# A GNN and attention layer on one core: masks, second score pair and two maxima one pipeline step earlier, second layer norm and store one step later

## The chip, the cores and the metric

The kernel runs on one core of one Trainium2 chip. The core has TensorE (matmuls, in the profile PE, with its weight loads as PEld), VectorE (DVE), ScalarE (ACT), GpSimd (POOL) and SyncE (SP), which here issues all DMAs. Each engine works through its own instructions in order and waits on semaphores for the others. The metric is the device time of one execution in microseconds (us), as the median over runs.

## The reference

For 128 graphs of 128 nodes with 256 features (x) and a 128x128 matrix each (adj):

```python
H = (adj != 0)                                  # incidence, w = adj's first row
xw = x @ W1.T                                   # hypergraph convolution, 256 -> 512
out = Dinv * (H @ (Binv * (H.T @ xw))) + b1
h = layer_norm(relu(out), gamma, beta)
y = hypergraph_conv(h, adj, W2, b2) + x         # 512 -> 256
x1 = layernorm(x + y)
q, k, v = x1 @ Wq.T + bq, x1 @ Wk.T + bk, x1 @ Wv.T + bv       # 8 heads of 32
scores = (q @ k.T) * 32 ** -0.5 * (adj + adj)   # the mask multiplies
attn = softmax(scores)
out = layernorm(x1 + (attn @ v) @ Wo.T + bo)
```

Inputs and outputs are float32.

## The kernel before

**Groups and steps.** The graphs are worked on in 32 groups of four. A group passes through four stages: *front* (incidence, degrees, the propagator PT, the propagated x in px), *back* (first convolution a0 to a3, relu and its layer norm, second convolution o20 and o21, first layer norm, giving x1), *proj* (x1 transposed in xt, q, k, v) and *attn* (scores, mask, softmax, context, output, second layer norm, store). One pipeline step, an object `Section`, works on four groups at once, one in each stage: front of group n + 1, back of n, proj of n - 1, attn of n - 2. The first three steps and the last three are written out, the 29 between are a hardware loop (`Fori`). Each engine has its own function `emit`, which issues its instructions of a step in an order written out by hand, and `emit_last` for the last step, which holds only attn of group 31.

**Banks.** TensorE writes its tiles into a ring of four PSUM banks in the order of the list `TILES`; a step has 40 tiles. `claim` makes TensorE wait until the tile that stands four places earlier has been read: the table `released` says by which semaphore. For a copy in two halves (px, pr, xt, ct) ScalarE writes the high half, then DVE subtracts it from the bank and so gives the low half (`..._lo`), which releases the bank. pt tiles (the transposed scores) are released by p_all, which the second of ScalarE's two exponentials raises (`exponential` writes p_hi, `exponential_full` writes p_full); GpSimd's `exponentials_low` makes p_lo of both. The tile names: a0 to a3 first convolution; xt0, xt1 x1 transposed; q, k, v; ht incidence transposed; pr0 to pr3 propagated hidden rows; o20, o21 second convolution; s0, s1 shared edges; px0, px1 propagated x; pt00 to pt31 transposed scores (slice 0 to 3, half 0 and 1); c0 to c3 context; ct0, ct1 context transposed; y0, y1 output. "skip" is an empty place.

**Scores.** Four more banks (`scores`) hold one pair of graphs of a group. `score_pair` fills them with pair 0 or pair 1; DVE's `mask_scores` multiplies each of the four slices by adj_mask and writes sm; `row_max` takes the maxima mx; GpSimd's `subtract_max` subtracts them in place; TensorE's `scores_transposed` (pt) transposes sm. Score pair 0 stands at the end of the step in which the group is in proj, score pair 1 near the beginning of the next one, where DVE also does all masks and maxima.

**Layer norms.** `residual_stats`, `residual_variance` (DVE), `residual_rstd` (GpSimd) and `normalise_x1` (ScalarE) are the first one's; `output_stats`, `output_variance`, `output_rstd` and `normalise_out` the second one's, whose result SP's `store` writes out. GpSimd also prepares the residuals: `double_x`, `bias_x`, `row_term` and `residual1` for the first, `residual2` for the second.

**Preparation.** In step 1 weights are prepared among the work of group 0: `weight_products` on TensorE, `row_constants`, `centred_weights` (it ends the second convolution's weights, w2_ready) and `projections_low` on DVE, `projection_halves` on ScalarE.

**Loads.** SP loads x, adj and, a second time, adj as the mask. Its waits are

```python
def load_adj(i):
    sp.wait_ge(ht_ready, i)
def load_x(i):
    sp.wait_ge(px_hi, 2 * i)
    sp.wait_ge(x_doubled, i)
def load_mask(i):
    sp.wait_ge(sm_ready, G * i)
def store(o):
    sp.wait_ge(y_ready, G * o + G)
```

Of the kernel before, what the change touches and what calls it, by code (L numbers as in the profile page):

```python
# [59 lines left out]
class Section:  # L60
# [5 lines left out]
    def __init__(self, front, back, proj, attn, first_use, shift, before):  # L66
        self.front, self.back, self.proj, self.attn = front, back, proj, attn
# [26 lines left out]
def gnn_kernel(nc, x, adj, w1t, w2t, w_proj, b1, vec_cols, vec_rows, out):  # L94
# [11 lines left out]
    with ctx:  # L106
# [141 lines left out]
        def sections(eng, emit, emit_last):  # L248
# [3 lines left out]
            def section(front, back, proj, attn):  # L252
                nonlocal tiles, last
                s = Section(front, back, proj, attn, tiles // RING, tiles % RING, last)
                tiles, last = tiles + len(s.tiles), s.order[-RING:]
                return s

            emit(section(0, None, None, None))
            emit(section(1, 0, None, None))
            emit(section(2, 1, 0, None))  # L260
            steps, uses = GROUPS - 3, len(TILES) // RING
            assert len(TILES) % RING == 0 and [tile for tile, _ in last] == TILES[-RING:]
            with eng.Fori(2, GROUPS - 1) as n:

                last = Section(n, n - 1, n - 2, n - 3, 0, 0, []).order[-RING:]
                emit(Section(n + 1, n, n - 1, n - 2, (n - 2) * uses + tiles // RING, tiles % RING, last))
            tiles += steps * len(TILES)
            last = Section(GROUPS - 1, GROUPS - 2, GROUPS - 3, GROUPS - 4, 0, 0, []).order[-RING:]
            emit(section(None, GROUPS - 1, GROUPS - 2, GROUPS - 3))
            emit(section(None, None, GROUPS - 1, GROUPS - 2))  # L270
            emit_last(section(None, None, None, GROUPS - 1))
# [5 lines left out]
        def _(sp):  # L277
# [37 lines left out]
            load_x(3)  # L315
            with sp.Fori(2, GROUPS - 2) as n:
                load_adj(n + 2)
                load_mask(n - 1)
                load_x(n + 2)
                store(n - 2)  # L320
            load_mask(GROUPS - 3)
            store(GROUPS - 4)
            load_mask(GROUPS - 2)
# [8 lines left out]
        def _(pe):  # L332
# [203 lines left out]
            def emit(s):  # L536
                f, b, p, j = s.front, s.back, s.proj, s.attn
                front, back, proj, attn = (n is not None for n in (f, b, p, j))
                if front:
                    skip_bank(s, f)  # L540
# [834 lines left out]
```

## Time and profile before

| | |
|---|---|
| median of 3 runs | 1376.62 us (1376.28 to 1379.2) |
| the profiled execution | 1379.9 us |
| its span, first to last instruction | 1378.0 us |
| PE busy, mean granted clock | 1323.5 us (96%), 0.980 |
| DVE, ACT, POOL busy | 1109.3, 896.3, 989.8 us |
| steps | 3 + 29 (loop) + 3 |

Busy is time with an instruction under way; matmuls are pipelined and their ends are modelled, so that short gaps between them can be missing from PE's idle time. The granted clock is a share of full speed (2.4 GHz). Starts of instructions are measured from the start of the span.

### The profile page before, as it was taken

How to read it: one execution, taken by the hardware profiler on the slowest of the kernel's cores; microseconds unless marked ns; L12 is line 12 of the kernel's file. 1: busy time of each engine (PE TensorE's matmuls, PEld its weight loads, DVE VectorE, ACT ScalarE, POOL GpSimd, SP SyncE). 2: the span in 40 equal slices, each digit the busy share in tenths (PEclk: the TensorE clock that was granted, in tenths of full speed). 3: DMA queues.
4: the chain of work that ended last, by engine and by line, in shares of the span. 5: the costliest groups of instructions: out<-in, count | busy, mean ns of one | idle time of the engine just before them, and what ended most of it. 6: DMA issues, size and time to landing. Idle time of an engine off the chain costs nothing.

```text
span 1378.0 us, 37442 instructions
## 1 busy us (share of the span) xinstructions
PE 1323.5 (96%) x13207; PEld 1199.2 (87%) x13207; DVE 1109.3 (80%) x2652; ACT 896.3 (65%) x1734; POOL 989.8 (72%) x753
## 2 busy tenths in 40 slices
PE   6699999999999999999999999999999999999965
PEld 5699998989999898999988899989899998989854
DVE  5688888888888888888888888888888888898745
ACT  3366667776666776666777666677666667766543
POOL 3567777777787777777787777777777878777542
PEclk9899999999999999999999999999999999999976
DMA  4001111110110110110011010011111001110000
GB/s 133 22 24 47 30 32 44 46 45 31 46 30 30 46 46 30 46 46 31 30 46 46 30 46 30 30 46 46 39 37 46 30 30 46 46 38 15 24 9 31
DMA packets 70020, 53.30 MB, mean 39 GB/s; under 512 B 2288, under 2 KB 69488, under 8 KB 70000
## 3 DMA queue, kind: packets, MB, share of 16 engines
q1 hardware_dynamic: 70000, 53.03, 12.0%
q8 instruction: 13, 0.21, 0.1%
q14 instruction: 7, 0.06, 0.0%
HBM read 36.25 MB, written 16.78 MB: 38 GB/s over the span
## 4 chain that ended last, share of the span: by engine, by line
PE 94%; DVE 2%; issue 1%; POOL 1%; ACT 1%; DMA 1%; SPq 0%; ACTq 0%; POOLq 0%; DVEq 0%
PE ring L371 54%; PE ring L440 9%; PE ring L504 8%; PE ring L514 6%; PE scores L495 5%; PE ring L422 4%; PE ring L523 3%; PE ring L460 2%; PE ring L406 2%; PE ring L397 1%; POOL sm L1290 1%; DMA p_full<-in_w1t 1%; DVE sm L1036 0%; DVE mx L1043 0%; POOL z_rstd L1226 0%
## 5 line engine op out<-in xcount | busy, mean ns | idle before, releaser
L1290 POOL TENSOR_TENSOR sm<-sm,mx 128x1024 f32<-128x1024 f32 x128 | 244.1, 1908 | 153.0 <-DVE mx L1043 153.0
L1296 POOL TENSOR_TENSOR p_lo<-p_full,p_hi 128x1024 f16<-128x1024 f32 x124 | 265.3, 2151 | 14.0 <-ACT p_full L709 14.0
L703 ACT ACTIVATE p_hi<-ring,p_bias 128x512 f16<-128x512 f32 x256 | 175.3, 698 | 7.3 <-PE ring L504 7.3
L709 ACT ACTIVATE p_full<-ring,p_bias 128x512 f32<-128x512 f32 x256 | 177.6, 710 | 0.0
L643 ACT ACTIVATE px_hi<-ring 128x512 fp32r<-128x512 f32 x64 | 38.3, 598 | 201.1 <-PE ring L422 201.1
L943 DVE TENSOR_TENSOR pr_lo<-ring,pr_hi 128x512 fp32r<-128x512 f32 x128 | 88.4, 691 | 90.9 <-ACT pr_hi L643 85.0
L1036 DVE TENSOR_TENSOR sm<-scores,adj_mask 128x1024 f32<-128x1024 f32 x128 | 155.1, 1218 | 0.0
L1043 DVE TENSOR_REDUCE mx<-sm 128x8 f32<-128x1024 f32 x128 | 154.8, 1211 | 0.0
L504 PE MATMUL ring<-ident,sm 128*128 128x128 f32 x1024 | 146.3, 277 | 5.2 <-POOL sm L1290 5.2
L643 ACT ACTIVATE pr_hi<-ring 128x512 fp32r<-128x512 f32 x128 | 77.3, 605 | 107.2 <-PE ring L440 107.2
L1226 POOL TENSOR_TENSOR z_rstd<-z_var,neg_half 128x2 f32<-128x2 f32 (+1 forms) x96 | 77.8, 810 | 89.3 <-DVE z_var L988 71.7
L504 PEld LDWEIGHTS ring<-ident,sm 128*128 128x128 f32 x1024 | 121.2, 143 | 16.5 <-POOL sm L1290 4.8
L440 PE MATMUL ring<-PTr,r 128*128 128x128 f32 x1024 | 132.0, 277 | 0.0
L440 PEld LDWEIGHTS ring<-PTr,r 128*128 128x128 f32 x1024 | 123.9, 191 | 3.0 <-issue 0.2
L973 DVE SCALAR_TENSOR_TENSOR z<-ring,node_scale,res 128x256 f32<-128x256 f32 x128 | 56.1, 480 | 60.2 <-PE ring L371 60.2
L1284 POOL TENSOR_TENSOR res<-x,b_rows 128x1024 f32<-128x1024 f32 x32 | 76.4, 2386 | 34.0 <-DVE z L998 34.0
L371 PE MATMUL ring<-w_hi,pr_hi 128*128 128x256 f32 x512 | 89.5, 298 | 10.7 <-issue 7.0
L936 DVE SCALAR_TENSOR_TENSOR r<-ring,node_scale,b_rows 128x512 f32<-128x512 f32 x128 | 90.2, 743 | 5.2 <-PE ring L371 5.2
L514 PE MATMUL ring<-v_hi,p_hi 128*128 128x33 f16 x1024 | 86.6, 178 | 5.0 <-issue 3.9
L371 PE MATMUL ring<-w_hi,px_hi 128*128 128x512 f32 x256 | 88.8, 428 | 1.9 <-DVE px_lo L943 1.3
L673 ACT ACTIVATE r<-r 128x512 f32<-128x512 f32 x128 | 78.1, 643 | 14.6 <-DVE r L936 13.9
L514 PEld LDWEIGHTS ring<-v_hi,p_hi 128*128 128x128 f16 x1024 | 80.3, 96 | 7.1 <-issue 4.5
(150 smaller groups left out, 3912.3 us busy)
## 6 DMA issues: line engine op xcount, KB each, us to landing
x_in<-in_x SPq DMA_DIRECT2D x32, 512.0 KB, 3.5
out_dram<-y_out SPq DMA_DIRECT2D x32, 512.0 KB, 2.9
adj_in<-in_adj SPq DMA_DIRECT2D x32, 256.0 KB, 2.9
adj_mask<-in_adj SPq DMA_DIRECT2D x32, 256.0 KB, 3.1
p_full<-in_w_proj SPq DMA_DIRECT2D x1, 1024.0 KB, 11.4
p_full<-in_w1t SPq DMA_DIRECT2D x1, 512.0 KB, 8.0
p_full<-in_w2t SPq DMA_DIRECT2D x1, 512.0 KB, 8.9
b_rows<-in_b SPq DMA_DIRECT2D x1, 256.0 KB, 5.3
```

The lines of the kernel that those rows point to most:

```text
L371: last = mm(dst, a, b, start=(m == 0), stop=(m == len(pairs) - 1))
L440: last = mm(bank[:, t * C:(t + 1) * C], r[:, g, t * C:(t + 1) * C], PTr[:, g, :], start=True, stop=True)
L504: last = nc.tensor.transpose(bank[:, h * C:(h + 1) * C], sm[:, g, h, t, :], ident[:])
L514: last = mm(bank[:, h * (HD + 1):(h + 1) * (HD + 1)], pT[a][:, g, h, :], v[b][:, g, h, :], start=m == 0, stop=m == 2)
L643: return nc.scalar.activation(dst, src, ACT.Copy)
L703: nc.scalar.activation(pT[0][:, g, t * QT:(t + 1) * QT, :].rearrange("p h c -> p (h c)"), bank[:], ACT.Exp, bias=p_bias[:])
L709: nc.scalar.activation(p_full[:, g, t * QT:(t + 1) * QT, :].rearrange("p h c -> p (h c)"), bank[:], ACT.Exp, bias=p_bias[:]).then_inc(p_al ...
L936: V.scalar_tensor_tensor(out=r[:, g, :], in0=bank[:], scalar=node_scale[:, g:g + 1], in1=b1_rows[:], op0=ALU.mult, op1=ALU.add).then_inc(p ...
L1036: V.tensor_tensor(sm[:, g, :, :, :], scores[:, :, g % 2, :, :], adj_mask[:, g, :].unsqueeze(1).unsqueeze(1).broadcast_to([128, QT, DT, C]) ...
L1043: V.tensor_reduce(mx[:, g, :, :], sm[:, g, :, :, :], AX.X, ALU.max).then_inc(mx_ready, 1)
L1290: P.tensor_tensor(sm[:, g, :, :, :], sm[:, g, :, :, :], mx[:, g, :, :].unsqueeze(3).broadcast_to([128, QT, DT, C]), ALU.subtract).then_inc ...
L1296: P.tensor_tensor(pT[1][:, g, :, :], p_full[:, g, :, :], pT[0][:, g, :, :], ALU.subtract).then_inc(p_lo, 1)
```

## The change

A fifth stage, *done*, is added: attn now ends with the output and its residual; the second layer norm (statistics, root, scaling) and the store of a group are emitted in the step after. `score_pair` 1, all four `mask_scores` and `row_max` of slices 0 and 1 move from attn into proj, so into the step before; `row_max` 2 and 3 stay in attn. One more step is written out ahead of the loop (four, then 28 in the loop, then three); their total of 35 stays. All engines have a new order within the step. `mask_scores` gets a wait: the exponentials must have read the slice of the group before. In SP's queue `load_x` now stands ahead of `load_adj`, also before the loop.

```diff
-TILES = ["skip", "a0", "a1", "xt0", "a2", "xt1", "pt00", "pt01", "a3", "q0", "pt10", "pt11", "q1", "k0", "pt20",
-         "c0", "ht", "pt21", "k1", "pr0", "pr1", "pt30", "pr2", "pt31", "o20", "c1", "c2", "c3", "pr3", "ct0", "s0",
-         "s1", "ct1", "o21", "y0", "y1", "px0", "px1", "v0", "v1"]
+TILES = ["a0", "a1", "a2", "xt0", "xt1", "pt00", "a3", "pt01", "q0", "pt10", "q1", "ht", "k0", "k1", "pr0", "pr1",
+         "pt11", "pt20", "c0", "pt21", "pr2", "pt30", "pt31", "o20", "pr3", "c1", "c2", "c3", "o21", "ct0", "ct1",
+         "s0", "s1", "skip", "y0", "y1", "px0", "v0", "px1", "v1"]
...
+            load_x(1)
             load_adj(1)
-            load_x(1)
+            load_x(2)
             load_adj(2)
-            load_x(2)
...
                 dve.wait_ge(mask_loaded, 16 * j + 16)
+                if later(j):
+                    dve.wait_ge(p_all, DT * (G * j - G + g + 1))
...
             def emit_last(s):
-                j = s.attn
-                mask_scores(s, j, 0)
-                mask_scores(s, j, 1)
-                row_max(s, j, 0)
-                row_max(s, j, 1)
-                mask_scores(s, j, 2)
-                mask_scores(s, j, 3)
+                j, o = s.attn, s.done
                 row_max(s, j, 2)
                 row_max(s, j, 3)
+                output_stats(o)
+                output_variance(o)
                 exponentials_low(j, 0)
                 exponentials_low(j, 1)
+                exponentials_low(j, 2)
+                exponentials_low(j, 3)
                 softmax_sums(s, j, 0)
                 context(s, j, 0)
-                exponentials_low(j, 2)
                 softmax_sums(s, j, 1)
                 context(s, j, 1)
-                exponentials_low(j, 3)
```

SP's queue before the loop, from the mask of group 0 on. Before:

```order
L291 DMA adj_mask<-in_adj 128x4x128
L295 DMA adj_in<-in_adj 128x4x128
L300 DMA x_in<-in_x 128x4x256
L295 DMA adj_in<-in_adj 128x4x128
L300 DMA x_in<-in_x 128x4x256
```

The same place in the changed kernel:

```order
L292 DMA adj_mask<-in_adj 128x4x128
L301 DMA x_in<-in_x 128x4x256
L296 DMA adj_in<-in_adj 128x4x128
L301 DMA x_in<-in_x 128x4x256
L296 DMA adj_in<-in_adj 128x4x128
```

adj of group 1 now stands behind x of group 1.

ScalarE at the end of a step in the loop (PT is the propagator, x the result x1). Before:

```order
L643 ACTIVATE ct_hi<-ring 128x512
L639 REGISTER_ALU
L643 ACTIVATE px_hi<-ring 128x512 x2
L639 REGISTER_ALU
L643 ACTIVATE v_hi<-ring 128x16x32 x2
L714 REGISTER_ALU
L718 ACTIVATE x<-z,z_shift,z_rstd 128x256 x4
L722 REGISTER_ALU
L723 ISA
L725 ACTIVATE y_out<-z,z_shift,z_rstd 128x256 x4
```

and in the changed kernel:

```order
L728 ACTIVATE y_out<-z,z_shift,z_rstd 128x256 x4
L642 REGISTER_ALU
L646 ACTIVATE v_hi<-ring 128x16x32
L646 ACTIVATE px_hi<-ring 128x512
L642 REGISTER_ALU
L646 ACTIVATE px_hi<-ring 128x512
L646 ACTIVATE v_hi<-ring 128x16x32
L717 REGISTER_ALU
L721 ACTIVATE x<-z,z_shift,z_rstd 128x256 x4
```

The scaling of the output went ahead of the values (it is now of the group before), and px_hi of pair 0 behind v_hi of pair 0.

DVE in the last step, from the low halves of the last values on. Before:

```order
L1028 TENSOR_TENSOR v_lo<-ring,v_hi 128x16x32 x2
L1036 TENSOR_TENSOR sm<-scores,adj_mask 128x1024 x2
L1043 TENSOR_REDUCE mx<-sm 128x8 x2
L1036 TENSOR_TENSOR sm<-scores,adj_mask 128x1024 x2
L1043 TENSOR_REDUCE mx<-sm 128x8 x2
L1022 TENSOR_TENSOR p_lo<-p_full,p_hi 128x1024 x2
L1049 RECIPROCAL rinv<-ring 128x8
L1055 TENSOR_TENSOR cx<-ring,rinv 128x256
L1022 TENSOR_TENSOR p_lo<-p_full,p_hi 128x1024
```

and in the changed kernel:

```order
L1032 TENSOR_TENSOR v_lo<-ring,v_hi 128x16x32 x2
L1049 TENSOR_REDUCE mx<-sm 128x8 x2
L1008 BN_STATS z_stats<-z 128x6 x4
L1014 BN_AGGR z_mv<-z_stats 128x2 x4
L1016 TENSOR_REDUCE z_var<-z_mv 128x4
L1017 TENSOR_REDUCE z_neg<-z_mv 128x4
L1026 TENSOR_TENSOR p_lo<-p_full,p_hi 128x1024 x4
L1055 RECIPROCAL rinv<-ring 128x8
L1061 TENSOR_TENSOR cx<-ring,rinv 128x256
```

The masks and two maxima are gone from it, the statistics of group 30 have come in, and all four p_lo stand ahead of the first sum.

## Rows read from the trace of the kernel before

**Rows 1.** The page, busy time of each engine (share of the span) and its instructions.

```profile
PE 1323.5 (96%) x13207; PEld 1199.2 (87%) x13207; DVE 1109.3 (80%) x2652; ACT 896.3 (65%) x1734; POOL 989.8 (72%) x753
```

**Rows 2.** Stretches: length, PE, PEld, DVE, ACT, POOL busy, granted clock, DMA.

```profile
36.00:40.00 4.00, 0.00 (x1) 0.03 (x1) 3.83 (x3) 0.00 (x0) 4.00 (x3) 0.51 0.00 0
...
600.00:700.00 100.00, 99.92 (x989) 90.55 (x987) 84.51 (x212) 65.45 (x127) 74.95 (x61) 1.00 0.12 38
...
1300.00:1340.00 40.00, 28.98 (x276) 25.31 (x276) 18.48 (x34) 19.41 (x34) 20.13 (x14) 0.74 0.06 20
```

**Rows 3.** Who waited for whom, weight loads, 200 to 1200 us: total, times, longest.

```profile
PEld ring L371 <- ACT p_full L709: 5.5, 25, 0.2
...
PEld ring L371 <- DVE ct_lo L943: 4.3, 24, 0.2
PEld ring L504 <- POOL sm L1290: 4.1, 25, 0.2
```

**Rows 4.** Timeline of all engines, 668 to 671 us: start, length, engine, line, operation.

```profile
669.71 0.69 ACT L709 ACTIVATE p_full<-ring,p_bias 128x512 f32<-128x512 f32 x1
...
669.87 0.60 PE L504 MATMUL ring<-ident,sm 128*128 128x128 f32 x4
...
670.45 0.73 PE L371 MATMUL ring<-xt_hi,wk_hi 128*128 128x512 f32 x2
```

**Rows 5.** Timeline of PE, the first products of a0 in three steps.

```profile
654.59 0.70 PE L371 MATMUL ring<-w_hi,px_hi 128*128 128x512 f32 x2
...
695.17 0.70 PE L371 MATMUL ring<-w_hi,px_hi 128*128 128x512 f32 x2
...
1262.99 0.73 PE L371 MATMUL ring<-w_hi,px_hi 128*128 128x512 f32 x2
```

**Rows 6.** The page's groups: busy us, mean ns of one, idle before and its releaser.

```profile
L1296 POOL TENSOR_TENSOR p_lo<-p_full,p_hi 128x1024 f16<-128x1024 f32 x124 | 265.3, 2151 | 14.0 <-ACT p_full L709 14.0
...
L943 DVE TENSOR_TENSOR pr_lo<-ring,pr_hi 128x512 fp32r<-128x512 f32 x128 | 88.4, 691 | 90.9 <-ACT pr_hi L643 85.0
...
L643 ACT ACTIVATE pr_hi<-ring 128x512 fp32r<-128x512 f32 x128 | 77.3, 605 | 107.2 <-PE ring L440 107.2
...
L1284 POOL TENSOR_TENSOR res<-x,b_rows 128x1024 f32<-128x1024 f32 x32 | 76.4, 2386 | 34.0 <-DVE z L998 34.0
```

**Rows 7.** Timeline of SP's DMAs and of GpSimd in the start.

```profile
9.93 1.81 SPq L295 DMA_DIRECT2D adj_in<-in_adj  x1
...
29.37 1.89 POOL L1252 TENSOR_TENSOR res_b<-x_in 128x1024 f32<-128x1024 f32 x1
...
31.84 0.42 SPq L295 DMA_DIRECT2D adj_in<-in_adj  x1
```

**Rows 8.** DMA issued at 31.8 us: size, us from issue to landing.

```profile
adj_in<-in_adj SPq DMA_DIRECT2D x1, 256.0 KB, 4.0
```

**Rows 9.** Timeline of PE and DVE in the start.

```profile
29.41 0.60 PE L397 MATMUL ring<-ident,adj_in 128*128 128x128 f32 x4
...
40.00 1.19 PE L371 MATMUL ring<-w_hi,pr_hi 128*128 128x256 f32 x4 [7.04 <-issue]
...
57.48 0.70 PE L371 MATMUL ring<-w_hi,px_hi 128*128 128x512 f32 x2 [1.32 <-DVE px_lo L943]
...
34.72 1.41 DVE L874 TENSOR_TENSOR sm<-sm,scores 128x256 f32<-128x256 f32 x4
```

**Rows 10.** Timeline of PE in the end, and the chain that ended last.

```profile
1303.03 1.08 PE L460 MATMUL ring<-ident,x 128*128 128x128 f32 x4 [2.80 <-ACT x L718]
...
1339.38 1.17 PE L495 MATMUL scores<-k,q 32*128 32x128 f32 x32
...
1348.82 4.74 POOL sm L1290 x2
```

**Rows 11.** DVE's p_lo and GpSimd's subtract_max: ns of one, least, median, most.

```profile
L1022 DVE TENSOR_TENSOR p_lo<-p_full,p_hi x4: 1216/1564/2425, 1349.9 to 1357.3; 128x1024 f16<-128x1024 f32 x4
...
L1290 POOL TENSOR_TENSOR sm<-sm,mx x128: 1893/1900/2878, 90.5 to 1350.7; 128x1024 f32<-128x1024 f32 x128
```

More of the change, by code:

```diff
@@ L60, with __init__ @@
 class Section:
[L66 to L67 removed]
+    def __init__(self, front, back, proj, attn, done, first_use, shift, before):
+        self.front, self.back, self.proj, self.attn, self.done = front, back, proj, attn, done
         self.first_use, self.shift = first_use, shift
@@ L536, in emit @@
             def emit(s):
[L537 to L540, printed above, removed]
+                f, b, p, j, o = s.front, s.back, s.proj, s.attn, s.done
+                front, back, proj, attn, done = (n is not None for n in (f, b, p, j, o))
                 if back:
@@ L732, in emit @@
             def emit(s):
-                f, b, p, j = s.front, s.back, s.proj, s.attn
-                front, back, proj, attn = (n is not None for n in (f, b, p, j))
-                if proj:
-                    xt_high(s, p, 0)
+                f, b, p, j, o = s.front, s.back, s.proj, s.attn, s.done
+                front, back, proj, attn, done = (n is not None for n in (f, b, p, j, o))
                 if back:
@@ L740, in emit @@
                 if proj:
+                    xt_high(s, p, 0)
                     xt_high(s, p, 1)
@@ L1061, in emit @@
             def emit(s):
-                f, b, p, j = s.front, s.back, s.proj, s.attn
-                front, back, proj, attn = (n is not None for n in (f, b, p, j))
-                if attn:
-                    mask_scores(s, j, 0)
+                f, b, p, j, o = s.front, s.back, s.proj, s.attn, s.done
+                front, back, proj, attn, done = (n is not None for n in (f, b, p, j, o))
                 if back:
@@ L1298, in emit @@
             def emit(s):
-                f, b, p, j = s.front, s.back, s.proj, s.attn
-                front, back, proj, attn = (n is not None for n in (f, b, p, j))
+                f, b, p, j, o = s.front, s.back, s.proj, s.attn, s.done
+                front, back, proj, attn, done = (n is not None for n in (f, b, p, j, o))
                 if attn:
@@ L1314, in emit @@
                 if attn:
+                    exponentials_low(j, 0)
                     subtract_max(s, j, 3)
+                if front and later(f):
+                    double_x(f)
+                if attn:
                     exponentials_low(j, 1)
@@ L1318, in emit @@
                     exponentials_low(j, 3)
-                if front and later(f):
-                    double_x(f)
-                    bias_x(f)
                 if back:
                     residual_rstd(b, 0)
+                if done:
+                    output_rstd(o)
                 if front and later(f):
+                    bias_x(f)
                     row_term(f)
+                if back:
+                    residual_rstd(b, 1)
                 if proj:
                     residual2(s, p, attn)
-                if attn:
-                    output_rstd(j)
-                if back:
-                    residual_rstd(b, 1)
                 if front and later(f):
```

209 lines of the change are left out of this document (110 added, 99 removed).

## The prediction

> **What bounds the kernel now.** I read the page's busy times first, then the busy time by stretch, then who waits in the steady part, then both ends as timelines. TensorE is busy 96% of the span [rows 1]. By stretch this is no average: between 600 and 700 us it is busy 99.92 of 100 us at full clock, and DVE is free 15.49, ScalarE 34.55 and GpSimd 25.05 us of it, while between 1300 and 1340 it is busy only 28.98, at a mean clock of 0.74 [rows 2], and the timeline of the start has a gap of 7.04 us [rows 9]. So a changed order can gain or lose in three places only: small gaps hidden inside "busy" in the loop, the start, and the end.
>
> In the loop one step takes (1262.99 - 654.59) / 15 = 40.56 us [rows 5]. The modelled ends of matmuls hide short stalls, but the weight loads do not: three places wait in every step, 5.5 us in 25 steps for ScalarE's p_full, 4.3 in 24 for DVE's ct_lo, 4.1 in 25 for GpSimd's sm, 0.22, 0.18 and 0.16 us each [rows 3]. One of them in full: four transposes begin at 669.87, four others of that form take 0.43 us, but the next product begins only at 670.45, 0.05 us after the p_full that had to free its bank ended (669.71 + 0.69) [rows 4]. So 0.15 us is lost there, 0.17 in the same way before o21, some 0.10 before pt20: **0.42 us of each step is waiting**, and 40.14 is matmuls.
>
> **The change: what it moves.** No matmul, activation or copy is added or removed; only one wait is new (mask_scores waits until the exponentials have read the same slice of sm of the group before). What moves: score pair 1, four masks and two maxima go one step ahead; the second layer norm's statistics, roots, scaling and its store go one step later; and the order within a step is new on all engines.
>
> **1. The loop.** TensorE's work without stalls, tile by tile in the new order, by the distances between the starts of the 40 tiles in the step from 654.59 to 695.17 [rows 5] (512-column tile 1.40, 256-column pair 2.86, four transposes 0.43, pr 0.90, score pair 1.11 and 0.10 to enter it, c 0.60), comes to the same 40.1, plus 0.1, estimated, because px0, v0, px1, v1 now alternate (the first pair of products after another kind takes some 0.08 longer, twice more). What counts is whether the new order waits. A PSUM bank comes back after four tiles, so I laid each release against the tile that claims the bank. A copy by ScalarE starts 0.2 after its tile's end and takes 0.60, DVE's low half 0.69, GpSimd's p_lo 2.15 [rows 6], an exponential 0.69, with 0.57 from one to the next. The closest are:
> - o21 (claims pr3's bank): 0.2 + 0.60 + 0.03 + 0.69 = 1.5 after pr3; c1 to c3 lie between, 1.85. Slack 0.3.
> - o20 (claims pt21's): 0.2 + 0.57 + 0.69 = 1.5; pr2, pt30, pt31 lie between, 1.75. Slack 0.25.
> - c3 (needs p_lo of slice 3): GpSimd starts it when the last of four exponentials ends, some 0.25 early.
> - a0 (needs px_lo of pair 0): px_hi 0 now stands behind v_hi 0 on ScalarE, so 0.2 + 0.5 + 0.6 + 0.03 + 0.69 = 2.0 after v0; px1 and v1 lie between, 2.35. Slack 0.35.
> - pt00: its sm no longer waits for a maximum in this step. GpSimd's residual2 (2.39 [rows 6]) and residual1, as long, come first and end 2.7 us into the step, subtract_max 1.9 later, 4.6; pt00 stands at 5.1. Slack 0.4.
> - the new wait: mask 1 comes at 20 us of the step, the exponentials that it waits for end at 17.6. Nothing, cover 2.5. Behind it on DVE would wait the maxima and z1; if it were late, o21 and the layer norm would follow.
>
> The three old stalls have no successor in this layout. I take -0.42 + 0.1, **-0.30 us a step, times 29 = -8.7 us**. Bounds: -0.42 x 29 = -12.2 if the alternation costs nothing; 0 if the close hops, each known to some 0.2 us, take it back.
>
> **2. The start.** SP's queue is in order. Before, adj of group 1 is issued at 9.93, long ahead; x of group 1 has to wait for double_x of group 0 on GpSimd (29.37 + 1.89 = 31.26 [rows 7]) and goes then. Now x stands first, so adj takes the place of adj's next issue at 31.84 and lands as that one, 4.0 us later, at 35.8 [rows 7, 8]. The transposes of adj (ht), now at 29.41 [rows 9], begin at 36.0. They stand ahead of pr0 to pr2, and incidence stands on DVE ahead of all pr_lo and of centred_weights. TensorE has then been idle since 29.4 and goes on at half clock: the records show 0.51 after a gap like it [rows 2]. ht 0.9 and three pr 4.3 (2.7 if warm, 5.3 if all cold): 41.2; copy and low half 1.5: 42.7. From there centred_weights to the first w2 product took 40.00 - 34.72 = 5.3 [rows 9], now some 4.1, because GpSimd's residual1, which ran beside the cast, is long done (an estimate; 48.0 without it): 46.8 instead of 40.00. The 7.04 us gap there hides nothing, since what is late is its cause. From o20 to a0 of the next step it is 57.48 - 40.00 = 17.5 [rows 9]; in the new order (o21's second half waits for pr_lo 3, which stands behind the four weight halves, then s0, s1, px0) I add up 17.4. **+6.8 us**, bounds +5 and +8. Step 2 then also does score pair 1, which TensorE formerly did in the next, full step or, for the last group, in an idle stretch: **+1.2**.
>
> **3. The end**, from the last a0 (1262.99 [rows 5]) to the end (1378.0), 115.0 us in four pieces:
> - to the transposes of x1 of group 31: 1303.03 - 1262.99 = 40.0 [rows 10]; now 40.3. Score pair 0 no longer stands at its end but both pairs within, and y0 has less in front that hides ct_lo.
> - to the end of v1: 1339.38 - 1303.03 = 36.35 [rows 10]. Masks and maxima of pair 0 are done, so pt00 to pt11 follow at once; then GpSimd's chain of four p_lo ends c3 at 20.3 instead of 23.7; score pair 1 lies in the ct_lo wait. 32.2.
> - to the last subtract_max: 1353.56 - 1339.38 = 14.2 [rows 10], with 1348.82 + 4.74 as its end. Before: two masks, two maxima, twice. Now: residual2, which waits for y1, then four subtractions with output_rstd among them, 9.5.
> - the tail: 24.45. Now normalise_out of group 30 stands on ScalarE between the exponentials of slices 1 and 2 and waits for GpSimd, +1.2; DVE does all four p_lo before the first sum, and c2 claims c0's bank, so it comes after that sum: +1.3. 26.9.
>
> Together 108.9: **-6.1 us**, bounds -3 and -10 (half clock in piece 2 or not).
>
> In the last step DVE's p_lo took from 1216 to 2425 ns and one subtract_max 2878 instead of 1900 ns [rows 11], and the new order puts the four p_lo beside the last subtraction too; I left that 1.0 us out of the third piece since the overlap hangs on a few tenths. The Trainium skill, "SBUF — State Buffer", section "Who interferes with whom", says that a DVE instruction with two SBUF inputs and a GpSimd instruction that reads SBUF exclude each other for the whole of the instruction. The trace agrees as far as these two rows go. By that rule the end would win 5.1 and not 6.1.
>
> **Sum**: -8.7 + 6.8 + 1.2 - 6.1 = -6.8. The profiled execution took 1379.9 (span 1378.0), 3.3 above the median 1376.62; 1373.1 by its measure is **1369.8 us** as a median, 0.5% faster. A measurement of this kernel tells about 0.2% (2.8 us) from no change.
>
> **The rivals.**
> - *The loop gains nothing.* The order's close hops (0.25 to 0.4 of slack) wait about as much as the old ones. For it: the change moves only work that was hidden, and five hops are that close. Against: the three measured stalls lose their cause. 0 + 6.8 + 1.2 - 6.1 = +1.9: 1378.5, no measurable change.
> - *A hop that misses in each step, so slower.* Place: px_hi 0 behind v_hi 0 on ScalarE, and so a0. It decides when px_lo is 0.35 + 0.3 later than I laid it; from 0.85 the step is 0.2 longer than now: +5.8 + 1.9 = 1384. For it: in the old order px_hi has idle time in front. Against: DVE is free at that point.
> - *The start costs nothing*, because adj lands earlier or the w2 wait covers it (7.04 us idle). 1369.8 - 6.8 = 1363. For it: the gap's length. Against: its cause, centred_weights, stands on DVE behind incidence.
>
> **How the numbers follow.** Forecast 0.55 (1365 to 1374), no gain in the loop 0.25 (1375 to 1380), miss in each step 0.12, free start 0.08. Faster by over 0.2% means below 1373.9: 0.53 of the forecast, all of the last case and 0.05 of the second, 0.66. Slower, above 1379.4: 0.11 of the third case and 0.04 of the second, 0.15. Between: 0.19. The range from 1364 to 1380 leaves out the third case and most of the last.
>
> **What would show it.** Loop: the distance of two a0 divided by steps, 40.25; no weight load that waits for p_full, ct_lo or sm in every step. Start: adj's second issue after 31 us, ht at 36, first w2 product near 47, a0 of step 2 near 64. End: no mask after the last v1, last step's first subtract_max 2 to 3 us after it. I am wrong if a new releaser shows up in 25 or more steps, or if ht starts before 31.

## The result and the profile after

The changed kernel takes 1355.8 us (median of 4 runs, 1354.61 to 1357.23), against 1377.22 (1376.28 to 1379.2) for the kernel before beside it: ratio 0.9843, 95% interval 0.9826 to 0.986. Forecast were 1369.8 us and a range from 1364 to 1380: the sign was right, the gain is three times as large.

The busy time of each engine on the page of the kernel after, beside [rows 1]:

```profile
PE 1294.5 (96%) x13207; PEld 1195.2 (88%) x13207; DVE 1111.2 (82%) x2652; ACT 895.0 (66%) x1734; POOL 984.1 (73%) x753
```

The same instructions, and the busy times of the other engines moved by less than 6 us. TensorE's contains its short waits: 1323.5 became 1294.5 while the weight loads went only from 1199.2 to 1195.2. By stretch, as in [rows 2] (length, busy time of PE, PEld, DVE, ACT, POOL, clock, DMA):

```profile
600.00:700.00 100.00, 100.00 (x995) 92.38 (x994) 86.31 (x202) 69.65 (x136) 78.22 (x62) 1.00 0.15 47
1300.00:1340.00 40.00, 24.37 (x276) 21.57 (x277) 23.30 (x43) 18.14 (x33) 17.18 (x11) 0.71 0.08 27
```

The loop is denser (PEld 92.38 of 100 us, before 90.55); the end is as thin as it was. Who waited in the loop, weight loads from 200 to 1200 us, beside [rows 3]:

```profile
PEld scores L500 <- issue: 4.2, 25, 0.2
```

The waits for p_full, ct_lo and sm are gone, and none has come. The same table of before has two more rows, which the prediction did not use, without a named releaser: the weight loads ahead of the score pairs and of a0.

```profile
PEld scores L495 <- issue: 9.1, 25, 0.4
PEld ring L371 <- issue: 4.5, 25, 0.2
```

TensorE's timeline (start, length, instruction, idle time before it), beside [rows 5, 9, 10]:

```profile
34.68 1.09 PE L402 MATMUL ring<-ident,adj_in 128*128 128x128 f32 x4 [5.97 <-DMA adj_in<-in_adj]
...
45.24 0.98 PE L376 MATMUL ring<-w_hi,pr_hi 128*128 128x256 f32 x3 [4.77 <-issue]
...
56.52 0.88 PE L376 MATMUL ring<-w_hi,pr_hi 128*128 128x256 f32 x4 [3.70 <-DVE pr_lo L947]
...
63.70 0.47 PE L376 MATMUL ring<-w_hi,px_hi 128*128 128x512 f32 x1 [1.19 <-DVE px_lo L947]
...
611.00 0.63 PE L376 MATMUL ring<-w_hi,px_hi 128*128 128x512 f32 x2
...
1244.07 0.63 PE L376 MATMUL ring<-w_hi,px_hi 128*128 128x512 f32 x2
...
1284.53 0.74 PE L465 MATMUL ring<-ident,x 128*128 128x128 f32 x5 [3.18 <-ACT x L721]
```

The step of the loop can be read from one DVE instruction that stands in it once, node_scale. After:

```profile
64.06 0.15 DVE L934 TENSOR_REDUCE node_scale<-node_inv 128x4 f32<-128x4 f32 x1
...
97.10 0.14 DVE L934 TENSOR_REDUCE node_scale<-node_inv 128x4 f32<-128x4 f32 x1
...
137.65 0.15 DVE L934 TENSOR_REDUCE node_scale<-node_inv 128x4 f32<-128x4 f32 x1
...
1245.51 0.15 DVE L934 TENSOR_REDUCE node_scale<-node_inv 128x4 f32<-128x4 f32 x1
```

Before:

```profile
57.85 0.15 DVE L930 TENSOR_REDUCE node_scale<-node_inv 128x4 f32<-128x4 f32 x1
...
88.04 0.15 DVE L930 TENSOR_REDUCE node_scale<-node_inv 128x4 f32<-128x4 f32 x1
...
128.58 0.15 DVE L930 TENSOR_REDUCE node_scale<-node_inv 128x4 f32<-128x4 f32 x1
...
1264.37 0.15 DVE L930 TENSOR_REDUCE node_scale<-node_inv 128x4 f32<-128x4 f32 x1
```

From the third to the last of these rows are 28 steps: (1245.51 - 137.65) / 28 = 39.57 us after, (1264.37 - 128.58) / 28 = 40.56 before. So the spans (1378.0 and 1354.8, difference 23.2) come apart like this:

| part | forecast | measured |
|---|---|---|
| start, to a0 of step 2 | +6.8 | 63.70 - 57.48 = +6.2 |
| step 2 | +1.2 | 33.04 - 30.19 = +2.9 |
| loop | 29 x -0.30 = -8.7 | 1107.86 - 1135.79 = -27.9 over 28 steps (and one step at 40.55, no gain) |
| end, from the last a0 | -6.1 | (1354.8 - 1244.07) - 115.0 = -4.3 |

Parts of single executions hold to about 1 us: in the run with a changed last step below, whose start is that of after, the first node_scale row stands 1.15 us earlier (62.91 for 64.06).

**The loop is the part that was mis-sized.** Where do 0.99 us a step come from, if the waits known before were 0.42? I took the distance from the start of a tile to the start of the next on TensorE, tile by tile, for one step of each kernel. Most kinds of tile are within 0.1 us of what they were. The kinds that gained:

| tiles of a step | before | after |
|---|---|---|
| a0 to a3 | 5.93 | 5.68 |
| pr3 | 1.08 | 0.89 |
| ct0 and ct1 | 1.06 | 0.88 |
| ht | 0.47 | 0.36 |
| score pairs | 2.32 | 2.21 |
| y0, y1 (lost) | 2.83 | 2.94 |

Two readings are possible. A tile can have a price that hangs on its neighbours (changing from one kind of product to another), or these are further waits, each too short for the table of waits, which shows no gap under 0.15 us. Some differences cancel out: in both traces four transposes take 0.36 us from start to start with a 512-column product behind them and 0.44 with transposes behind them, and a product takes 1.48 behind transposes and 1.40 behind another product.

### The profile page after: what moved, and what is told of

Its sections match the earlier page's. It is cut to its first block, busy times and chain, and to the rows that moved or that the text cites. A ratio compares the mean times of both kernels' runs of the same rounds, so it can differ in the third digit from the quotient of the medians.

```text
span 1354.8 us, 37496 instructions
## 1 busy us (share of the span) xinstructions
PE 1294.5 (96%) x13207; PEld 1195.2 (88%) x13207; DVE 1111.2 (82%) x2652; ACT 895.0 (66%) x1734; POOL 984.1 (73%) x753
## 4 chain that ended last, share of the span: by engine, by line
PE 90%; DVE 3%; POOL 2%; issue 2%; ACT 2%; DMA 1%; SPq 0%; ACTq 0%; POOLq 0%; DVEq 0%
PE ring L376 52%; PE ring L445 8%; PE ring L509 8%; PE ring L519 6%; PE scores L500 5%; PE ring L427 4%; PE ring L528 2%; PE ring L411 2%; PE ring L465 2%; PE ring L402 1%; DMA p_full<-in_w1t 1%; POOL sm L1295 1%; POOL res L1289 1%; DVE sm L1042 0%; POOL res L1283 0%
## 5 line engine op out<-in xcount | busy, mean ns | idle before, releaser
L1295 POOL TENSOR_TENSOR sm<-sm,mx 128x1024 f32<-128x1024 f32 x128 | 240.3, 1899 | 0.0
L706 ACT ACTIVATE p_hi<-ring,p_bias 128x512 f16<-128x512 f32 x256 | 173.3, 692 | 11.3 <-PE ring L509 11.2
L712 ACT ACTIVATE p_full<-ring,p_bias 128x512 f32<-128x512 f32 x256 | 173.9, 697 | 0.0
L646 ACT ACTIVATE v_hi<-ring 128x512 f16<-128x512 f32 x64 | 38.4, 600 | 156.3 <-PE ring L376 156.3
L646 ACT ACTIVATE ct_hi<-ring 128x512 fp32r<-128x512 f32 x64 | 35.0, 595 | 115.0 <-PE ring L528 115.0
L676 ACT ACTIVATE r<-r 128x512 f32<-128x512 f32 x128 | 81.1, 635 | 27.0 <-DVE r L940 26.2
L1231 POOL TENSOR_TENSOR r_rstd<-r_var,neg_half 128x4 f32<-128x4 f32 x32 | 32.7, 1022 | 86.9 <-DVE r_var L964 86.9
L955 DVE BATCH_NORM_STATS2 r_stats<-r 128x6 f32<-128x512 f32 x128 | 84.9, 685 | 5.8 <-ACT r L676 5.6
```

Source lines behind the costliest of these rows:

```text
L646: return nc.scalar.activation(dst, src, ACT.Copy)
L706: nc.scalar.activation(pT[0][:, g, t * QT:(t + 1) * QT, :].rearrange("p h c -> p (h c)"), bank[:], ACT.Exp, bias=p_bias[:])
L712: nc.scalar.activation(p_full[:, g, t * QT:(t + 1) * QT, :].rearrange("p h c -> p (h c)"), bank[:], ACT.Exp, bias=p_bias[:]).then_inc(p_al ...
L1231: P.tensor_tensor(rstd, var, neg_half[:, 0:var.shape[1]], ALU.pow).then_inc(ready, 1)
L1295: P.tensor_tensor(sm[:, g, :, :, :], sm[:, g, :, :, :], mx[:, g, :, :].unsqueeze(3).broadcast_to([128, QT, DT, C]), ALU.subtract).then_inc ...
```

## The experiments

In what follows "step" is the distance of two node_scale rows, where a kernel has no median it had one timed run, and "waits" are TensorE's weight loads between 200 and 1200 us (total us, times, longest).

**The start: adj first.** The kernel after with

```diff
+            load_adj(1)
             load_x(1)
-            load_adj(1)
```

> The changed kernel, with the load of adj of group 1 ahead of the load of x of group 1 again (all else as changed). Theory (the start pays because adj stands behind x, which waits for double_x): ht begins near 29, the first w2 product near 40, a0 of step 2 near 57.5 instead of 63.7, and the time falls by the 6 us, to about 1349.6. Rival (the new order of step 1 itself costs it, with o21's second half behind the weight halves): ht early, but a0 of step 2 still at 60 or later, time 1353 or more. The distance of two a0 in the loop stays 39.57 either way.

Measured: 1349.72 us (1348.8 to 1350.91), ratio to before 0.9791 (0.9775 to 0.9807); TensorE:

```profile
28.49 0.60 PE L402 MATMUL ring<-ident,adj_in 128*128 128x128 f32 x4
...
38.53 1.20 PE L376 MATMUL ring<-w_hi,pr_hi 128*128 128x256 f32 x4 [6.76 <-DVE w_lo L883]
...
50.30 0.73 PE L376 MATMUL ring<-w_hi,pr_hi 128*128 128x256 f32 x4 [3.70 <-DVE pr_lo L947]
...
57.02 0.71 PE L376 MATMUL ring<-w_hi,px_hi 128*128 128x512 f32 x2 [0.76 <-DVE px_lo L947]
```

ht starts 6.19 us earlier and a0 of step 2 6.68: the order of two DMAs in one queue cost the start of the kernel after all that it lost. The gap ahead of the first w2 product is longer (6.76 for 4.77) and still the product comes earlier, as the prediction had it: what is late there is the gap's cause.

**The end: the other group's layer norm behind.** The kernel after, last step only, with the places told in brackets:

```text
 ScalarE
-                normalise_out(o)                (ahead of the exponentials of slice 2)
+                normalise_out(o)                (behind all exponentials)
 GpSimd
-                output_rstd(o)
                 subtract_max(s, j, 3)
+                output_rstd(o)
 VectorE
-                output_stats(o), output_variance(o)    (ahead of p_lo 0)
+                output_stats(o), output_variance(o)    (behind context 0, ahead of p_lo 2)
```

> The changed kernel, with another order in the last step alone: ScalarE scales the output of group 30 behind all exponentials, GpSimd takes its root behind the last subtract_max, DVE does its statistics behind the first context and takes each low half of the exponentials right ahead of a sum, as the kernel before did. Theory (the last step loses to GpSimd's root standing ahead of the last subtraction, 3.1 us where 1.2 were laid out, to ScalarE waiting for it, and to four low halves ahead of the first sum): end 4 to 5 us earlier, 1351 to 1352. Rival (the last step is set by residual2 and the subtractions and by half clock in the output products): 0 to 1 us.

Measured: 1353.04 us (1351.92 to 1353.51), ratio 0.9819 (0.9802 to 0.9835); span 1350.0, of which 1.2 of the gain lie in the start, so -3.6 in the end. GpSimd in the last step of the kernel after:

```profile
1315.97 5.60 POOL L1295 TENSOR_TENSOR sm<-sm,mx 128x1024 f32<-128x1024 f32 x3
1321.53 2.00 POOL L1231 TENSOR_TENSOR z_rstd<-z_var,neg_half 128x4 f32<-128x4 f32 x1
1323.67 1.05 POOL L1250 TENSOR_TENSOR z_shift<-z_neg,z_rstd 128x4 f32<-128x4 f32 x1
1324.68 1.89 POOL L1295 TENSOR_TENSOR sm<-sm,mx 128x1024 f32<-128x1024 f32 x1
```

VectorE's p_lo 0 in the same stretch:

```profile
1321.13 1.52 DVE L1026 TENSOR_TENSOR p_lo<-p_full,p_hi 128x1024 f16<-128x1024 f32 x1
```

And GpSimd with the edit:

```profile
1314.45 8.44 POOL L1295 TENSOR_TENSOR sm<-sm,mx 128x1024 f32<-128x1024 f32 x4
1326.67 1.99 POOL L1231 TENSOR_TENSOR z_rstd<-z_var,neg_half 128x4 f32<-128x4 f32 x1 [3.79 <-DVE z_var L1016]
```

The same root in the loop of after (least, median, most; the longest are those of 128x4):

```profile
L1231 POOL TENSOR_TENSOR z_rstd<-z_var,neg_half x77: 702/707/1007, 203.8 to 1193.9; 128x2 f32<-128x2 f32 x51, 128x4 f32<-128x4 f32 x26
```

Without root and shift between them, the four subtractions take 8.44 us in place of 10.60 (1326.57 - 1315.97), so 2.2 less. They end 3.7 us earlier (1322.89 for 1326.57), but 1.5 of that stood already at their start, 1.2 of it from the start of the kernel. The statistics then held up p_lo 2 on VectorE (from 1324.46 to 1326.57). The rest of the 3.6 belongs to the three moves together; no run took them apart.

**Is px0, v0, px1, v1 dear?** The kernel after with px0, px1, v0, v1, as before, in the list and on all engines.

```diff
-"px0", "v0", "px1", "v1"
+"px0", "px1", "v0", "v1"
```

> The changed kernel, with px0, px1, v0, v1 in place of px0, v0, px1, v1 on TensorE, ScalarE and DVE. The prediction held that the alternation costs 0.1 us a step: then the distance of two a0 falls from 39.57 to 39.47. Rival: alternation costs nothing (the four tiles take 4.65 us now and 4.76 before), 39.57 to 39.60. If ScalarE's px_hi 0 behind v_hi 0 makes a0 wait, 39.57 falls by that wait too.

Measured: 1356.19 us, step (1165.99 - 611.96) / 14 = 39.57. The alternation costs nothing (the last v takes 1.44 in place of 1.51, the first px 0.89 in place of 0.81); the 0.1 us that the prediction put on it was wrong.

**pr3 ahead of the contexts, in the kernel before:**

```diff
-"o20", "c1", "c2", "c3", "pr3", "ct0"
+"o20", "pr3", "c1", "c2", "c3", "ct0"
```

> The kernel before, with pr3 ahead of c1 to c3 instead of behind them, and DVE's low half of pr3 right behind z1. Theory (a tile behind the contexts pays because of its neighbour, not because of a wait; pr3 takes 1.08 there and 0.89 elsewhere): pr3 0.89, a step of 40.37, and no more than 0.05 reappears in ct0, which now follows c3. Rival 1 (the cost belongs to leaving the contexts and goes to whatever follows): ct0 0.43 + 0.19, step 40.56. Rival 2 (only late releases matter): step 40.56 but for what o21's wait for ct_lo loses or gains.

Measured: 1414.33 us, step 41.80 (most steps 41.6; four of the last 28 take 42.9 to 43.1, at a mean granted clock of 0.96 for 1.00). pr3 took 0.89, but:

```profile
PEld ring L523 <- issue: 28.8, 23, 1.3
```

L523 is the transposition of the contexts: ct0 now stands directly behind c3 and waits 1.25 us in each step; the row names no releaser, but in the step at 650 us VectorE's last cx ends at 656.98 and ct0 starts at 657.13. That was the first doubt about neighbours: 1.08 us from pr3 to ct0 can as well be 0.89 of pr3 and 0.19 of the same wait for cx. In the trace of before VectorE's last cx ends at 681.20 (the row below), the weight load of ct0 starts at 681.32, and the table of waits has no row for it. A second short wait went in this run: from s1 to ct1, whose bank pr_lo 3 frees, TensorE takes 0.45 here and 0.55 in before; and c2 takes 0.60 for 0.65.

```profile
680.78 0.42 DVE L1055 TENSOR_TENSOR cx<-ring,rinv 128x256 f32<-128x256 f32 x1
```

**The second score pair behind pt01, in the kernel before:**

```text
-a2, score pair 1, xt1, pt00, pt01
+a2, xt1, pt00, pt01, score pair 1
```

> The kernel before with the second score pair moved on TensorE from behind a2 to behind pt01, nothing else. Theory (the price of a tile depends on what stands ahead of it: the pair took 1.21 us behind a hidden product and 1.10 us behind a context's or a shared edge's tile): about -0.1 us a step, 40.45 instead of 40.56, the time 1374 to 1377 us. Rival (masks and maxima 2 and 3 become about 2.5 us later, VectorE gets behind, and subtraction, exponentials and contexts with it): a step of 40.8 or more, time from 1385 us.

Measured: 1404.34 us, step 41.39: the rival in its size, but not by its mechanism. Within it a2 took 1.48 for 1.57, so 0.09 us is lost on the tile ahead of a score pair. It is lost behind other tiles too: in after pt20 takes 0.53 ahead of a pair (pt11 0.44) and s1 0.54 (s0 0.45), so this price is paid twice a step in both kernels and is no part of the gain. What costs the time is a wait of pt00:

```profile
PEld ring L504 <- POOL sm L1289: 16.1, 24, 0.7
```

pt00 needs the subtraction of slice 0, which stands ahead of masks 2 and 3. GpSimd does it at the same place as before, 3.8 us behind a0 (a0 at 614.04 in before, 624.18 here):

```profile
617.79 1.90 POOL L1290 TENSOR_TENSOR sm<-sm,mx 128x1024 f32<-128x1024 f32 x1 [1.59 <-DVE mx L1043]
...
627.98 1.90 POOL L1289 TENSOR_TENSOR sm<-sm,mx 128x1024 f32<-128x1024 f32 x1 [1.59 <-DVE mx L1042]
```

But TensorE, without the pair's 1.10 us ahead of pt00, is there earlier and stands until 629.93. The second score pair in its old place covered this wait.

**k1 ahead of pt21, in the kernel before** (with k1's copy ahead of the exponentials of pt21 on ScalarE):

```diff
-"c0", "ht", "pt21", "k1", "pr0"
+"c0", "ht", "k1", "pt21", "pr0"
```

> The kernel before with k1 ahead of pt21 on TensorE and the copy of k1 ahead of the exponentials of pt21 on ScalarE, nothing else. Theory (the hop of k1, a wait of 0.16 us a step for p_full that took the bank free, goes, and the product of k1 is hidden behind nothing else): step 40.41 instead of 40.56, time about 1373 us. Rival (the whole gain of after comes from this one hop and the order around it): step 39.9 or less, time below 1360 us. Second rival (pt21 and its exponentials later, contexts later): step 40.6 or more.

Measured: 1370.26 us, step (1175.76 - 611.62) / 14 = 40.30. Of the old waits the one for p_full is gone, the others stand:

```profile
PEld scores L495 <- issue: 9.1, 25, 0.4
PEld ring L371 <- DVE ct_lo L943: 4.3, 24, 0.2
PEld ring L371 <- issue: 4.0, 25, 0.2
PEld ring L504 <- POOL sm L1290: 4.0, 25, 0.2
```

The prediction priced this hop at 0.15; taking it away gave 0.26, since ht 0.47, pt21 0.58, k1 1.51 became 0.39, 0.44, 1.47. The wait for sm that still stands in the table costs next to nothing: k0, the tile ahead of it, takes 1.41, and the same products without such a wait (a1) 1.40. This is a quarter of the loop's gain by one exchange, between tiles whose stages nobody touched.

**The order from o20 to s1 of after, stages as before:**

```diff
-"o20", "c1", "c2", "c3", "pr3", "ct0", "s0", "s1", "ct1", "o21", "y0"
+"o20", "pr3", "c1", "c2", "c3", "o21", "ct0", "ct1", "s0", "s1", "y0"
```

> The kernel before, all stages as they were, with the order of after between o20 and y0: o20, pr3, c1, c2, c3, o21, ct0, ct1, s0, s1, with the copies and low halves on ScalarE and VectorE in the order of after. From the distances of starts in the trace of before and after: pr3 1.08 to 0.89, ct0 and ct1 1.07 to 0.88, the wait of o21 or y0 for ct_lo of 0.13 us a step gone. Theory (the unexpected part of the gain is the order of tiles, not the stages): step 40.56 - 0.19 - 0.19 - 0.06 = 40.1, time 1377.2 - 29 x 0.45 = about 1364 us. Rival (these waits only move: o21 in front of ct makes y0 wait for ct_lo): step 40.4 to 40.6, time 1373 to 1378 us.

Measured: 1392.52 us (1391.94 to 1393.38), ratio 1.0107 (1.009 to 1.0124), step 40.97. The distances came as in after (pr3 0.89, contexts 1.82, o21 2.93, ct 0.88), 0.46 us less; but y0 behind s1 now waits, and from s1 to y0 TensorE takes 1.38 where s1 took 0.55:

```profile
PEld ring L371 <- DVE ct_lo L940: 23.3, 25, 0.9
```

**What hides ct_lo in after?** The kernel after with score pair 1 behind y1, its masks at the end of VectorE's step:

```text
-ct0, ct1, s0, s1, score pair 1, y0, y1, px0
+ct0, ct1, s0, s1, y0, y1, score pair 1, px0
```

> The kernel after with the second score pair on TensorE behind y1 instead of ahead of y0, and its two masks on VectorE at the end of the step, behind the low halves of v. The earlier run of the kernel before with the new order of contexts alone had y0 wait 0.83 us for ct_lo behind the two shared edges' tiles, since 1.0 us of work stood between ct1 and y0; in after the pair's 1.10 us stand there too. Theory (the pair's new place is what hides the low half of ct): y0 waits about 0.8 us a step, step 40.3 to 40.5 instead of 39.57, time about 1379 us. Rival (any place will do, since ct_lo is ready earlier in after): step 39.6 to 39.7, time 1355 to 1360 us.

Measured: 1438.72 us, step 42.2. The wait for ct_lo is the 0.83 expected (s0 and s1 0.99, then 1.82). Of the other 1.8 us 1.36 stand at xt0 and xt1 (2.23 for 0.87) and 0.22 at pt00: xt1 and pt00 wait for banks that VectorE releases with r, and r now stands behind the two masks; the expectation had not priced this. So the run shows the wait for ct_lo, and by its total the price of the two masks' new place as well.

```profile
PEld ring L465 <- DVE r L940: 27.1, 24, 1.1
PEld ring L376 <- DVE ct_lo L947: 22.3, 24, 0.9
```

**All order and no stage.** The kernel before with k1 first, the order from o20 to s1, and its *first* score pair between s1 and y0 to hide ct_lo:

```text
+"c0", "ht", "k1", "pt21", "pr0" ... "o20", "pr3", "c1", "c2", "c3", "o21", "ct0", "ct1", "s0", "s1",
+score pair 0 (of the next attention), "y0", "y1"
```

> The kernel before, all its stages as they were, but with three pieces of order: k1 ahead of pt21 (measured alone: step 40.56 to 40.30), the order of after from o20 to s1 (measured alone: pr3 1.08 to 0.89, contexts 1.88 to 1.82, ct 1.07 to 0.87, and a new wait of 0.83 us of y0 for ct_lo), and the first score pair of the next attention between s1 and y0 instead of at the step's end, to hide that wait. Its masks and maxima stay where they were. Theory (the gain is one of order, and needs no change of stage): 40.56 - 0.26 - 0.46 - 0.17 (the wait for ct_lo of before) + 0 to 0.2 = 39.7 to 39.9, time 1377.2 - 29 x 0.75 = about 1355 us, without the 6 us that after pays at the start. Rival (before's VectorE and GpSimd, with masks and maxima at the head of the step, cannot follow): a step of 40.3 or more, time 1370 us or more.

Measured: 1389.79 us (1388.28 to 1390.44), ratio 1.0083 (1.0066 to 1.01), step 40.86. From o20 to y0 TensorE runs as in after, within 0.02 us a tile (2.95, 0.89, 1.81, 2.93, 0.88, 0.99, 1.10). The head of the step pays: xt1 1.11 for 0.49, pt00 and pt01 1.01 for 0.79.

```profile
PEld ring L504 <- POOL sm L1287: 25.6, 49, 0.7
PEld ring L460 <- ACT x L717: 7.3, 25, 0.3
```

The head cannot follow: two masks and one maximum stand there on VectorE ahead of the subtraction that pt00 needs, and score pair 0, which stood ahead of a0, no longer gives them 1.1 us (mask 0 starts 1.4 us behind a0, in before 0.1). In after these are done a step earlier. So the rival is right for this order: without the move of the masks and maxima it gains nothing. It does not show that no order would; k1 ahead of pt21 alone gained 0.26 us a step. A kernel with only the masks and maxima moved was not run.

**And the second layer norm?** The kernel after with statistics, root and scaling back in the step of their attention (store as in after):

```diff
                 if attn:
                     output_residual(s, j, 1)
+                    output_stats(j)
+                    output_variance(j)
                 if front:
                     px_low(s, f, 0)
```

> The kernel after, with the second layer norm (statistics, variance, root, output) back in the step of its own attention: VectorE's statistics stand again between the second residual add and the low half of px; the store keeps its new place. In the trace of after, VectorE ends the second residual add at 609.01, idles 0.99 us and starts px_lo 0 at 610.00, which ends at 610.69, 0.31 us ahead of a0 at 611.00. The statistics took 2.12 us at that place in the kernel before (649.59 to 651.71). Theory (the moved statistics are what allows the order px0, v0, px1, v1 directly ahead of a0): px_lo 0 starts at about 611.15, 1.15 us later, a0 waits for it about 0.85 us in each of 29 steps, the step grows from 39.57 to about 40.4 and the time to about 1380 us. Rival (TensorE's waits are reached elsewhere in the step, so that VectorE's lateness is made good before it matters): step 39.6, time 1354 to 1358 us.

Measured: 1472.38 us, a step of 42.80 us near 600 us and 44.45 near 1100. a0 waits 1.0 us for px_lo (forecast 0.85); but VectorE, late, also releases the bank of xt0 late (claimed by pt01), which the expectation had left out and which costs twice as much:

```profile
PEld ring L509 <- DVE xt_lo L946: 48.3, 23, 2.3
PEld ring L376 <- DVE px_lo L946: 23.0, 23, 1.0
```

These waits make nearly all of the 3.2 us that a step has more near 600 us. The other 1.7 of the longer steps come with TensorE's clock, which in after stands at 1.00 in every step of the loop. Here it fell to half for 3.4 us in 16 steps of the loop, each time 0.7 to 1.6 us behind the end of a wait of pt01; why not in the others stays open, their waits are as long. The first of these windows is such a stretch, the other two are a short and a long step:

```profile
663.90:667.30 3.40, 3.40 (x11) 2.71 (x12) 3.15 (x9) 2.94 (x6) 0.00 (x0) 0.50 0.00 0
...
600.00:642.80 42.80, 40.31 (x415) 36.66 (x414) 34.20 (x83) 27.52 (x54) 30.66 (x24) 1.00 0.12 37
...
1090.00:1134.40 44.40, 41.93 (x414) 37.88 (x413) 34.22 (x83) 27.70 (x54) 30.77 (x24) 0.96 0.11 35
```

TensorE had stood 1.77 us ahead of pt01 until 663.10:

```profile
663.10 0.66 PE L509 MATMUL ring<-ident,sm 128*128 128x128 f32 x4 [1.77 <-DVE xt_lo L946]
```

**Neighbour or wait?** The kernel after with pr3 behind c3, as before, o21 still next:

```diff
-"o20", "pr3", "c1", "c2", "c3", "o21"
+"o20", "c1", "c2", "c3", "pr3", "o21"
```

> The kernel after with pr3 behind c3 again, as in the kernel before, and its low half on VectorE behind the product of context 3; everything else, the stages and o21 behind it, as in after. Theory (a tile's price hangs on the tile ahead of it: pr3 took 1.08 us behind c3 and 0.89 behind o20, the contexts 1.88 and 1.82): +0.2 to 0.25 us a step, 39.8, if pr_lo 3 is in time for the second half of o21, 1.47 us behind o21's start: 1355.8 + 29 x 0.22 = about 1362 us. Rival (the neighbour costs nothing and the 0.19 were a wait of the kernel before): 39.6, 1356 us. Second rival (pr_lo 3 too late): a wait of 0.3 us or more in o21, step 40.1 or more, and the row of TensorE's waits names pr_lo.

Measured: 1389.63 us (1388.83 to 1390.75), ratio 1.0086 (1.0069 to 1.0103), step 40.58. **My theory of neighbours falls for pr3**: behind c3 it takes 0.89, the same as behind o20. Here o21 follows it and in before ct0, but transposes behind a pr tile cost nothing either: pr1 and pr2, with pt30 and pt31 behind them, take 0.89 in before. That leaves the wait for cx for the 0.19. What was added are two waits, 0.75 us inside the contexts and 0.26 in o21:

```profile
PEld ring L519 <- issue: 16.5, 25, 0.7
PEld ring L376 <- DVE pr_lo L947: 4.9, 25, 0.2
```

The timelines name the first one. TensorE in one step, the last product of c2 and the first of c3:

```profile
1018.06 0.18 PE L519 MATMUL ring<-v_hi,p_lo 128*128 128x33 f16 x1
1018.82 0.18 PE L519 MATMUL ring<-v_hi,p_hi 128*128 128x33 f16 x1 [0.58 <-issue]
```

and GpSimd's last p_lo:

```profile
1016.58 2.14 POOL L1301 TENSOR_TENSOR p_lo<-p_full,p_hi 128x1024 f16<-128x1024 f32 x1 [0.65 <-ACT p_full L712]
```

It ends at 1018.72, 0.1 us before c3 starts. In after, pr3's 0.89 us ahead of the contexts cover this 0.75, with 0.14 to spare. In before a remainder of 0.05 stood in the same place (c2 0.65, and 0.60 wherever pr3 is ahead of the contexts).

**The best version.** The kernel after with adj first, the new places of ScalarE's `normalise_out(o)` and GpSimd's `output_rstd(o)` in the last step (not in the cut below), and VectorE's statistics ahead of p_lo 0 as in after, but sums and products of contexts between the p_lo:

```diff
+            load_adj(1)
             load_x(1)
-            load_adj(1)
...
                 output_stats(o)
                 output_variance(o)
                 exponentials_low(j, 0)
                 exponentials_low(j, 1)
-                exponentials_low(j, 2)
-                exponentials_low(j, 3)
                 softmax_sums(s, j, 0)
                 context(s, j, 0)
+                exponentials_low(j, 2)
                 softmax_sums(s, j, 1)
                 context(s, j, 1)
+                exponentials_low(j, 3)
```

> The kernel after with three edits that follow from the first experiments: the load of the second adjacency ahead of the load of the second x (measured: -6.1 us), the last step's output of the second layer norm on ScalarE behind all exponentials and GpSimd's root for it behind the last subtraction (both measured together with another order on VectorE: -3.6 us in the last step), and on VectorE the statistics stay ahead of p_lo 0, with sums and products of a context between the low halves, since in the former experiment the statistics behind the first context held up p_lo 2 and 3 from 1324.46 to 1326.57. Theory: 1355.8 - 6.1 - 3.6 - 0.5 to 1.0 = about 1345.5 us. Rival (the statistics ahead of p_lo 0 hold up c0 and with it the tail): 1346.5 to 1348 us. Both gains could overlap only if one lay in the other's stretch, start and end are 1,190 us apart: 1349.7 or more would need that.

Measured: 1345.79 us (1344.46 to 1346.25), ratio 0.9764 (0.975 to 0.9777), step 39.57. Its last a0 stands at 1237.47 and the span is 1343.0, so the start gives 6.6 and the end 5.2 us against after. The edits at both ends add up.

## Why the prediction was wrong in its size

1. **The loop, "0.42 us of each step is waiting, and 40.14 is matmuls"**: this is the step that failed. Gained were 0.99 us a step. The 0.42 were read off three gaps between weight loads, with the two rows that name no releaser left out; I took everything else between two starts for work and carried it over into the new order. That was wrong both ways. The distances from one tile's start to the next, as medians over the steps from 500 to 1200 us, show where the time was:

   | place in a step of before | lost | shown by |
   |---|---|---|
   | ht, pt21, k1 (wait for p_full, forecast 0.15) | 0.26 | k1 ahead of pt21 |
   | pr3 to ct0: wait for cx | 0.19 | pr3 takes 0.89 behind c3 too |
   | s1 to ct1: wait for pr_lo 3 | 0.10 | 0.55 became 0.45 with pr3 ahead of the contexts |
   | ct1 to o21: wait for ct_lo (forecast 0.17) | 0.16 | 0.60 became 0.44 in the runs with the order of after |
   | c2 to c3 | 0.05 | 0.65 became 0.60 with pr3 ahead of the contexts |
   | behind the two score pairs | about 0.1 | see below |
   | wait for sm ahead of pt20 (forecast 0.10) | 0.01 | k0 takes 1.41, a1 1.40 |

   Behind a score pair some tiles start late. In before xt1 takes 0.49 (0.44 in after), and pair 0 and a0 together 2.67; in after the second pair and y0 take 2.63, where pair and tile without such a neighbour would take 1.10 + 1.41 and 1.10 + 1.42. That is about 0.2 a step in before against 0.1. The added 0.1 for the alternation of px and v measured nothing. The named parts make about 0.87; the last 0.12 is spread over o20, c1, ct0 and others, and no run took it apart.

2. **"The close hops" held.** The five that were laid within 0.4 us of their limit do not wait in after, nor does the new wait of `mask_scores`. The runs show how near one is: 0.14 us at c3's p_lo. The rivals on this (nothing gained, a miss in each step) describe what becomes of kernels with one piece missing: steps of 40.6 to 44.5 us.
3. **The start** was right: ht forecast for 36.0 and found at 34.68, the first w2 product 46.8 and 45.24, a0 64 and 63.70, +6.2 for +6.8; its cause is shown by the run with adj first. The rival of a free start is refuted.
4. **Step 2** cost 2.9 and not 1.2: beside the second score pair (1.11) o21 took 4.38 us for 2.93, with an idle time of 1.18 for pr_lo 3 (at 87.27). Step 3 had no gain yet (40.55), because pt00 waited 0.8 us for sm (at 101.70). This made the result worse by 1.7 against the sum.
5. **The end** won 4.3 for 6.1. The first piece (40.5, forecast 40.3) was right, the second better (30.8 for 32.2), the third was 11.2 for 9.5: GpSimd's root took 2.00 us and the shift 1.05 ahead of the last subtraction. With 1.0 set down for that, as the prediction's aside on contention did, the sum would have been 5.1. The Trainium skill, "SBUF — State Buffer", section "Who interferes with whom", lets a VectorE instruction with two SBUF inputs and a GpSimd instruction that reads SBUF run only one after the other. Here the trace agrees: the root began 1.12 us before p_lo 0 ended (1321.13 + 1.52 = 1322.65) and took 2.00, where it takes 1.01 in the loop, and it is the later one that was held up. The tail was 28.2 for 26.9; no run took that apart.

Together: -19.2 (loop), +1.7 (step 2), -0.6 (start), +1.8 (end) = -16.3. From the 1373.1 us forecast for a profiled execution that makes 1356.8, and the profiled one took 1356.6. Its median lies 0.8 us below it; in before the distance is 2.7 from the median beside it (1377.22), which is why the medians differ by 21.4 and the profiled executions by 23.3.

**What the new stages are for**, then: they let TensorE's order be chosen so that it does not wait. The second layer norm out of the way lets px_lo and xt_lo come in time, and the second score pair hides ct_lo; both were shown by putting them back, the second with a further wait for r that the masks' new place brought. That the masks and maxima done a step ahead give VectorE and GpSimd time at the head of the step is argued from the waits of the reordered kernel before, not shown. Whether the stages gain anything in the old order was not run. The rows of after show nothing of this, only the runs with one piece missing do.

## To carry to other kernels

The sum of named waits is no measure of what TensorE waits, in neither direction: here a named gap of 0.16 us between weight loads cost 0.01, and waits of 0.19 and 0.10 had no row. To forecast a new order, compare the distance between the starts of the same kind of tile in several places, with the same kind of tile ahead of it and behind it, and take the smallest as its work: the excess over it is waiting, named or not. And where a pipeline has closed all gaps, edits to it can cost more than they seem to move, because VectorE's lateness comes back through each bank that it releases, and where TensorE stood 1.8 us in each step, its clock fell at times as well.

## What was not expected

- One exchange of two tiles (k1 and pt21), 0.15 us of named waiting a step, was worth 0.26 us, about 8 us in all.
- 2.1 us of VectorE's statistics put back ahead of px_lo made the step 3.2 us longer at full clock, and 4.9 us where the granted clock stood at 0.50 for 3.4 us of the step.
- Taking away score pair 1 from ahead of pt00 cost 0.8 us a step: it had covered a wait for the subtraction.
- A GpSimd root of 512 elements takes 1.01 us in the loop, beside a two-input VectorE instruction 2.00.
